# A three-layer attention block: a new order of the work within a step on every engine, and the third layer in two offset groups of heads

### Which function is being tuned?

```python
x = x + tanh(g_xattn[0]) * L0_xattn(layernorm(x), ctx, ctx, mask)       # scores clipped to +-100
x = x + tanh(g_ffn[0])   * L0_ffn(layernorm(x), ...)   # f, i, g gates; c = f*c + i*g over the sequences
x = x + tanh(g_xattn[1]) * L1_xattn(layernorm(x), ctx, ctx, group_prob, mask2)  # softmax * group_prob
x = x + tanh(g_ffn[1])   * L1_ffn(layernorm(x), ...)

def L1_ffn(x):
    q, k, v = split(x @ W_qkv + b_qkv)
    attn_out = softmax(q @ k.T / sqrt(16)) @ v           # 16 heads
    gate = softmax(x @ W_gate + b_gate)
    combine = the top two of gate, zero elsewhere        # [tokens, 8]
    moe_out = sum over e of combine[e] * (x @ W_experts[e] + b_experts[e])
    return attn_out + moe_out
```

### What was edited?

The order of every engine's work in a step is new in all three layers. Layer 2 now runs as the other two do, in two groups of eight heads (`NH` units each): the first group's `second` and `products` come in the step of the sequence, the second group's in the next step; its shift is made and moved in two halves. The sums and the number of large matmuls are the same; a step of layer 2 has two more small transposes, one more small copy and one more small DMA for the shift.

```diff
+        NH = [n // 2 for n in NU]
-        shift_ready = signal("shift_ready", 2, 2, 1)
-        shift_moved = signal("shift_moved", 32, 32, 16)
+        shift_ready = signal("shift_ready", 2, 2, 2)
+        shift_moved = signal("shift_moved", 32, 32, 32)
-        def tile_of(u):
-            return u % 4 // 2, 2 * (u // 4) + u % 2
+        def tile_of(L, u):
+            width = NH[L] // 2
+            return u % NH[L] // width, width * (u // NH[L]) + u % width
...
             def second_layer(slot, m, n, l, r, p, ahead):      # GpSimd
                 if p is not None:
                     before_tanh(p)
+                if n is not None:
+                    load_group(1 - slot, n)
+                if p is not None:
                     gated_previous(p)
+                if n is not None:
+                    keys_mask(1, 1 - slot, n)
+                if p is not None:
                     after_tanh(p)
-                if n is not None:
-                    keys_mask(1, 1 - slot, n)
+                    spread_root(1, p)
+                if n is not None:
+                    rows_mask(1, n)
+                if p is not None:
+                    load_ctx(1, p)
                 if ahead is not None:
                     load_x(1, ahead)
-                if n is not None:
-                    rows_mask(1, n)
-                    load_group(1 - slot, n)
                 if p is not None:
-                    spread_root(1, p)
                     load_mask(1, p)
                 if m is not None:
                     load_residual(1, m)
-                if p is not None:
-                    load_ctx(1, p)
...
             def first_layer(slot, m, n, l, r, p):      # VectorE, its beginning
+                if r is not None:
+                    cell_rows(r)
                 if m is not None:
                     maximum(0, m, 0)
                     maximum(0, m, 1)
                     maximum(0, m, 2)
-                if r is not None:
-                    cell_rows(r)
-                if m is not None:
                     maximum(0, m, 3)
...
             def second_layer(slot, m, n, l, r, p):      # TensorE, its middle
                     tops(1, slot, m, 3, l)
+                if n is not None:
+                    keys(1, n)
                 if l is not None:
                     second(1, 1 - slot, l, 4, m)
-                if n is not None:
-                    keys(1, n)
-                if l is not None:
                     second(1, 1 - slot, l, 5, m)
                     products(1, 1 - slot, l, 2)
-                if m is not None:
-                    shift_half(1, m, n, l, 0)
-                if l is not None:
                     second(1, 1 - slot, l, 6, m)
                     second(1, 1 - slot, l, 7, m)
-                if m is not None:
+                if n is not None:
+                    vals(1, n)
+                if m is not None:
+                    shift_half(1, m, n, l, 0)
                     tops(1, slot, m, 4, l)
...
```

More of the change, by code:

```diff
@@ L811, in first_layer @@
                     exponential(0, m, 1)
-                    move_half(0, slot, m, 1)
+                if r is not None:
+                    gate(r, 0)
+                    gate(r, 1)
+                if m is not None:
                     exponential(0, m, 2)
@@ L892, in experts_body @@
[L892 to L903, removed]
-                        act.activation(comb_t[:], work[0:3 * 32, 1, 0:S], ACT.Copy).then_inc(comb_t_ready.sem, 1)
+                    exponential(2, m, 0)
@@ L1136, in first_layer @@
                     clip(1 - slot, l, 4)
+                    clip(1 - slot, l, 5)
+                    clip(1 - slot, l, 6)
+                if m is not None:
+                    shift_half(0, m, 0)
+                if l is not None:
+                    clip(1 - slot, l, 7)
+                if m is not None:
+                    maximum(0, m, 4)
+                if n is not None:
+                    queries_low(0, n)
+                if m is not None:
+                    maximum(0, m, 5)
                 if r is not None:
@@ L1290, in combine, with third_layer @@
                                   ALU.subtract).then_inc(comb_ready.sem, 1)
-            def experts_body(L, slot, m, n, l, r, p):
-                other = 1 - slot
-                for u in range(16):
-                    if m is not None:
-                        maximum(2, m, u)
-                    if u == 3 and n is not None:
-                        dve.wait_ge(xt_ready.sem, xt_ready.at(2, n))
-                        dve.tensor_tensor(turned_parts[:, other, 1], work[:, 0, :].rearrange("p (k t) -> p k t", k=KT),
-                                          turned_parts[:, other, 0].bitcast(F32), ALU.subtract).then_inc(xt_low.sem, 1)
-                    if n is not None and u == 9:
-                        queries_low(2, n)
-                if m is not None:
-                    shift(2, m)
+            def third_layer(slot, m, n, l, r, p):
+                if m is not None:
+                    maximum(2, m, 0)
+                    maximum(2, m, 1)
+                    maximum(2, m, 2)
+                if n is not None:
+                    rows_low(1 - slot, n)
+                if m is not None:
+                    maximum(2, m, 3)
+                    maximum(2, m, 4)
+                    maximum(2, m, 5)
+                    maximum(2, m, 6)
+                    maximum(2, m, 7)
+                    shift_half(2, m, 0)
+                if p is not None:
+                    stats_of(2, p)
                 if n is not None:
                     keys_low(2, n)
+                    queries_low(2, n)
+                if p is not None:
+                    normalised(2, p)
+                if m is not None:
+                    maximum(2, m, 8)
+                    maximum(2, m, 9)
+                    maximum(2, m, 10)
+                    maximum(2, m, 11)
+                    maximum(2, m, 12)
+                    maximum(2, m, 13)
+                    maximum(2, m, 14)
+                    maximum(2, m, 15)
                 if l is not None:
-                    attended(2, l)
+                    attended(2, l, tiles=(0,))
+                    attended(2, l, tiles=(1,))
                 if n is not None:
-                    values(2, other, n)
-                if n is not None:
+                    values(2, 1 - slot, n)
                     logits(n)
@@ L1450, in keys_half, with vals, vals_tile @@
                     ins.then_inc(k_made.sem, 1)
-            def vals(L, n, xp=None, m=None):
-                if m is not None:
-                    pe.wait_ge(shift_t_ready.sem, shift_t_ready.at(2, m))
+            def vals(L, n):
                 pe.wait_ge(kl_ready.sem, kl_ready.at(L, n))
-                if L < 2:
-                    ins = rows(work[:, 0, :], ctx_t, w[f"wv{L}"], tiles=1, M=S2)
-                else:
-                    for t in range(QT):
-                        ins = rows3(work[:, t, 0:D + E], t, xp, ws["wv2_gate"])
-                ins.then_inc(v_made.sem, 1)
+                rows(work[:, 0, :], ctx_t, w[f"wv{L}"], tiles=1, M=S2).then_inc(v_made.sem, 1)
+            def vals_tile(n, m, slot, t):
+                if t == 0:
+                    pe.wait_ge(kl_ready.sem, kl_ready.at(2, n))
+                elif m is not None:
+                    pe.wait_ge(shift_t_ready.sem, shift_t_ready.at(2, m, 1))
+                else:
+                    pe.wait_ge(ql_ready.sem, ql_ready.at(2, n))
+                ins = rows3(work[:, t, 0:D + E], t, turned_parts[:, slot], ws["wv2_gate"])
+                if t == QT - 1:
+                    ins.then_inc(v_made.sem, 1)
             def tops(L, slot, m, u, l=None):
@@ L1680, in first_layer @@
                     tops(0, slot, m, 2, l)
+                    tops(0, slot, m, 3, l)
+                if r is not None:
+                    turn_recurrent(r)
                 if l is not None:
+                    second(0, 1 - slot, l, 4, m)
                     products(0, 1 - slot, l, 2)
+                    second(0, 1 - slot, l, 5, m)
+                    second(0, 1 - slot, l, 6, m)
+                if n is not None:
+                    queries(0, n)
+                if l is not None:
+                    second(0, 1 - slot, l, 7, m)
+                if m is not None:
+                    tops(0, slot, m, 4, l)
                 if n is not None:
@@ L1791, in second_layer @@
                     shift_half(1, m, n, l, 1)
-                    second(1, slot, m, 3, m)
                 if l is not None:
@@ L1795, in second_layer @@
                 if m is not None:
-                    products(1, slot, m, 0)
+                    second(1, slot, m, 3, m)
                 if l is not None:
@@ new lines, in expert, with turn_combined @@
+                ins = mm3(dense[:, t, :], [xp[:, part, k, t * P:(t + 1) * P] for part in range(2)],
```

(114 more changed lines are left out.)

477 lines of the change are left out of this document (198 added, 279 removed).

### Where does the old version spend its time?

The page is one execution under the profiler, slowest core; times in us unless marked ns, Lnnn a source line. Parts: engine busy times, 40 slices in busy tenths (PEclk is TensorE's granted clock), DMA queues, the critical chain, the costliest instruction groups (busy, mean ns, idle before and its releaser), DMA issues.

```text
span 2967.9 us, 62409 instructions
## 1 busy us (share of the span) xinstructions
PE 2619.9 (88%) x18632; PEld 1984.9 (67%) x18632; DVE 2069.0 (70%) x4705; ACT 1296.9 (44%) x2788; POOL 1025.9 (35%) x1175
## 2 busy tenths in 40 slices
PE   2899999999998488888888884899999999999998
PEld 1788888888887365555665663566767666767665
DVE  5778878878876167777777774666666666666665
ACT  0344444444443133343333431455555555555554
POOL 2344434434433444444444431122222222222221
PEclk8899999999999789999999997999999999999999
DMA  4444444444442256666666652444444444444442
GB/s 124 120 127 125 113 119 127 114 122 124 117 122 63 68 150 162 159 155 152 152 160 160 159 140 76 104 106 95 93 103 103 105 105 93 96 100 107 104 100 55
DMA packets 218078, 347.33 MB, mean 117 GB/s; under 512 B 64312, under 2 KB 177120, under 8 KB 205728
## 3 DMA queue, kind: packets, MB, share of 16 engines
q1 hardware_dynamic: 181360, 250.51, 34.5%
q0 software_dynamic: 30144, 91.03, 11.6%
q10 hardware_dynamic: 6512, 5.03, 0.6%
HBM read 218.51 MB, written 124.78 MB: 116 GB/s over the span
## 4 chain that ended last, share of the span: by engine, by line
PE 66%; POOL 8%; DVE 8%; issue 8%; DMA 5%; ACT 3%; SPq 0%; POOLq 0%; DVEq 0%; ACTq 0%
PE dense L1366 19%; PE score L1366 17%; PE work L1366 13%; PE o_ps L1366 10%; DMA ctx_t<-in_ctx_t 4%; DVE top L1012 3%; PE work L1615 2%; PE work L1378 2%; DVE y L1097 2%; DVE y L1088 1%; POOL turned_parts L523 1%; POOL by_layer L516 1%; POOL cell L518 1%; POOL by_layer L515 1%; PE work L1515 1%
## 5 line engine op out<-in xcount | busy, mean ns | idle before, releaser
L1012 DVE TENSOR_REDUCE top<-score 128x4 f32<-128x480 f32 (+1 forms) x1024 | 664.7, 671 | 405.8 <-PE score L1366 397.7
L729 ACT ACTIVATE probs<-score 128x512 f32<-128x512 f32 (+1 forms) x768 | 444.1, 598 | 324.4 <-PE score L1366 322.7
L1366 PE MATMUL score<-k_stack,q_stack 96*128 96x240 f32 (+1 forms) x1536 | 482.8, 391 | 31.1 <-DVE top L1012 20.8
L1366 PE MATMUL dense<-parts_w,turned_parts 128*128 128x512 f32 (+1 forms) x1920 | 487.0, 373 | 0.5 <-DVE att L1082 0.5
L1366 PE MATMUL score<-q_stack,k_stack 100*120 100x256 f32 (+1 forms) x2048 | 451.8, 315 | 10.4 <-DVE top L1012 9.7
L1366 PEld LDWEIGHTS score<-q_stack,k_stack 100*120 100x120 f32 (+1 forms) x2048 | 322.4, 187 | 148.6 <-issue 68.7
L1366 PEld LDWEIGHTS score<-k_stack,q_stack 96*128 96x128 f32 x1536 | 298.3, 196 | 108.1 <-DVE top L1012 63.8
L1366 PEld LDWEIGHTS dense<-parts_w,turned_parts 128*128 128x128 f32 x1920 | 325.1, 189 | 44.7 <-issue 0.7
L1366 PE MATMUL dense<-turned_parts,parts_w 128*128 128x256 f32 x2304 | 320.4, 289 | 21.2 <-POOL turned_parts L523 20.7
L1366 PEld LDWEIGHTS dense<-turned_parts,parts_w 128*128 128x128 f32 x2304 | 291.8, 192 | 29.7 <-POOL turned_parts L523 27.5
L1366 PE MATMUL o_ps<-probs,vx 128*32 128x256 f32 (+1 forms) x3072 | 240.3, 392 | 1.1 <-ACT probs L721 1.0
(11 more groups left out here) (174 smaller groups left out, 4405.2 us busy)
## 6 DMA issues: line engine op xcount, KB each, us to landing
q_d<-qhl SPq DMA_DIRECT2D x192, 256.0 KB, 2.3
q_stack<-q_d SPq DMA_DIRECT2D x96, 512.0 KB, 4.8
q_stack<-q_d SPq DMA_DIRECT2D x96, 256.0 KB, 5.5
k_stack<-k_d SPq DMA_DIRECT2D x192, 128.0 KB, 7.4
k_stack<-k_d SPq DMA_DIRECT2D x384, 60.0 KB, 5.2
x_d<-y SPq DMA_DIRECT2D x64, 256.0 KB, 2.2
x_in<-x_d POOLq DMA_DIRECT2D x64, 256.0 KB, 3.7
x_res<-x_d POOLq DMA_DIRECT2D x64, 256.0 KB, 3.7
```

The source lines that it names most:

```text
L729: act.activation(at, score[0:KQ[L], u % 2, :], ACT.Exp, scale=SCALE).then_inc(probs_ready.sem, 1)
L1012: dve.tensor_reduce(top[:, t, heads * j:heads * (j + 1)], score[:, u % 2, 0:heads * keys].rearrange("p (h k) -> p h k", h=heads), AX.X, AL ...
L1366: return pe.matmul(dst, lhs, rhs, start=start, stop=stop, skip_group_check=True)
```

### How fast was the old version?

| | |
|---|---|
| median of 3 runs | 2989.26 us (2984.36 to 2999.96) |
| the profiled execution's own time | 2969.6 us |
| its span in the profile | 2967.9 us |
| PE / PEld / DVE busy | 2619.9 / 1984.9 / 2069.0 us |
| ACT / POOL busy | 1296.9 / 1025.9 us |
| mean granted TensorE clock | 0.971 of full speed |

### What was predicted before the run?

The prediction took TensorE to bound all three layers, with only its idle time to be won. Its terms, 58 + 10 + 22 + 6 = 96 us off 2989, gave 2893 us, with a range of 2815 to 2960 us.

### Did it help?

The kernel now needs 6.2% less time.

| | before | after |
|---|---|---|
| median | 2986.81 us (2983.32 to 2999.96, 4 runs) | 2803.14 us (2802.62 to 2810.87, 4 runs) |
| profiled execution, its span | 2969.6 us, 2967.9 us | 2810.87 us, 2809.2 us |
| PE / PEld / DVE busy | 2619.9 / 1984.9 / 2069.0 us | 2558.6 / 1978.1 / 2010.1 us |
| ACT / POOL busy | 1296.9 / 1025.9 us | 1301.4 / 1030.3 us |
| mean granted TensorE clock | 0.971 | 0.967 |

The ratio is 0.9385, with a 95% interval of 0.9364 to 0.9406: 184 us less by the medians, where 96 us had been forecast.

The account below looks back on a forecast made before the run.

Parts of the forecast that it names:

- Layer 2: forecast 6 us: In layer 2, spreading maxima and exponentials saves 16 us, less perhaps 10 us in the closing step: net 6 us.
- half of the named waits: In layer 2, spreading maxima and exponentials over the step saves half the named waits, 16 us over 32 steps.
- The 10 us forecast for the end of the layer: In layer 2, the last sequence's second group runs alone in the closing step, costing perhaps 10 us.
- Layer 0: forecast 22 us: In layer 0, waits for the cell's rows and first gate, 38 us over 32 steps, shrink; 22 us counted.
- the 16 us that the prediction took off for a denser front part: In layer 0, VectorE pacing TensorE in the step's front part gives back 16 us of the 38 us.
- Layer 1: forecast 68 us: In layer 1, 58 us from the key projection's wait for the context's load and 10 us from smaller waits.
- The main term: In layer 1, the key projection's 1.8 us a step wait for the context's load vanishes: 58 us over 32 steps.
- The 10 us for smaller waits: In layer 1, less delay per step may shrink some of the smaller waits too: 10 us allowed.
- The way to a slower kernel: TensorE loses 1.5 us more a step in layers 0 and 2, layer 1 gains 58 us: near 3030 us; slower: 0.07.

### Why was the prediction right in its direction and wrong in its size?

The forecast was 96 us less; 184 us were measured, outside its range. What set the outcome: layer 2's step fell from 33.51 to 30.84 us (83 us by the profiles; 84 us when layer 2 alone was changed), layer 0's from 27.90 to 26.59 us (41 us), and layer 1 gave the rest, 52 to 57 us at a like clock. TensorE does the same large matmuls in all three. What went is time in which it stood, and nearly half of that in layer 2: there the waits for VectorE's maxima and ScalarE's exponentials were larger than the idle time of the profile shows, as PE's busy time a step fell too, from 32.3 to 30.8 us, with the same large matmuls.

**Layer 2: forecast 6 us, measured 83. This step failed.** The prediction took the idle time between matmuls, 33 us of 900 in the profile before, as all that could be won, counted half of the named waits of 1.0 us a step (16 us), and took 10 us off for the end of the layer. In fact the whole idle time went, 1.2 us a step or 38 us, and PE's busy time itself fell:

```profile
1900.00:2700.00 800.00, 770.43 (x5013) 554.99 (x5014) 540.42 (x1303) 431.95 (x985) 199.99 (x187) 1.00 0.44 100
```

These 770.43 us of 800 at 33.51 us a step are 32.3 us, and 898.82 of 900 after the change at 30.84 are 30.8 us, at a granted clock of 1.00 in both. The work had not shrunk, there are even two more small transposes. So about 1.5 of the 2.67 us a step had been waiting that the profile counted as busy, since the ends of matmuls are modelled. (By the median steps, 34.08 and 31.13 us, it is 1.7 of 2.95.) The Trainium skill, "Perfetto Trace Analysis", section "Tensor Engine Instruction (MATMUL, LD_WEIGHTS)", says that the start of a TensorE instruction is recorded and its end is estimated from its size; this trace agrees, with the 1.5 us of busy time that vanished. So the waits are read here from start to start. In the timeline of PE in the kernel before, in the middle of a step of layer 2:

```profile
2325.08 0.73 PE L1366 MATMUL score<-k_stack,q_stack 96*128 96x512 f32 x2
2326.27 0.50 PE L1366 MATMUL score<-k_stack,q_stack 96*128 96x512 f32 x1 [0.46 <-DVE top L1012]
2326.61 1.56 PE L1366 MATMUL dense<-parts_w,turned_parts 128*128 128x512 f32 x6
2328.29 0.39 PE L1500 MATMUL work<-ident,shift_hl 128*32 128x128 f32 x2
2329.09 1.09 PE L1630 MATMUL dense<-ident,att_t 128*128 128x128 f32 x8 [0.42 <-ACT att_n L870]
```

and the like pieces after the change:

```profile
2306.43 0.74 PE L1380 MATMUL score<-k_stack,q_stack 96*128 96x512 f32 x2
2307.00 0.90 PE L1380 MATMUL work<-parts_w,turned_parts 128*128 128x264 f32 x6
...
2314.83 1.57 PE L1380 MATMUL dense<-parts_w,turned_parts 128*128 128x512 f32 x6
2316.33 1.07 PE L1380 MATMUL o_ps<-probs,vx 128*32 128x256 f32 x16
2317.33 0.39 PE L1528 MATMUL work<-ident,shift_hl 128*16 128x128 f32 x2
2317.47 0.94 PE L1380 MATMUL dense<-parts_w,turned_parts 128*128 128x512 f32 x3
```

From the start of the two score matmuls to the next start are 1.19 us before and 0.57 us after: 0.62 us lost, of which the profile names 0.46. The six expert matmuls take 1.68 against 1.50 us: 0.18 us lost, none named. The turn of the shift takes 0.80 against 0.14 us: 0.66 us lost, 0.42 named. These three places of one step are 1.5 us, of which the profile names 0.9 and hides 0.6.

The mechanism, as read from these orders and timelines, is one of filling. Before, the shift's round trip through ScalarE and a DMA had to be covered by other matmuls: a block of experts, the turn of the attended rows and the values, 6.6 us from 2326.27 to 2332.88 without one score. Those matmuls were then missing between the units of the two runs of 16, where each use of a score bank waits for a maximum of 688 ns or an exponential of 601 ns. With two groups, the scores of one group cover the shift of the other, and the experts spread over the step. Two measurements carry this. With maxima and exponentials of layer 2 cut to half of their columns the kernel before gained 1.38 us a step and the kernel after 0.45, so 0.9 us a step of the gain hang on their length. And with just four half experts pulled out from between five exponentials of the new layer 2, the kernel lost 1.58 us a step again, 2854.6 instead of 2803.1 us. The part at the middle of the step, about 0.8 us, is read from the starts and was not isolated, and what makes up the remaining 1 us stays open. Nor did a run separate the two groups from the new filling. The 10 us forecast for the end of the layer, where the last group runs alone, did not show: the last output comes 17.0 us behind the one before it in the kernel before and 16.8 us in the kernel after. The first output came 5.7 us later, counted from the last one of layer 1.

**Layer 0: forecast 22 us, measured 41.** The waits named were right, 17.7 us for the cell's rows and 12.4 us for the first gate in 25 steps, 1.2 us a step, and both are gone. The term was mis-sized by the 16 us that the prediction took off for a denser front part in which VectorE would set the pace: the step fell by 1.31 us, a little more than the two waits, and PE idles 6 us of 700. That VectorE was busy 80% of the time before (76% after) did not mean that its work stands in PE's way. No run isolated this layer.

**Layer 1: forecast 68 us, 58 for the context's load and 10 for the rest; measured 39 in the pair of profiles, 52 to 57 at a like clock** (731.8 us with 16 us at the lower clock, 675.1 and 680.1 us with 9 and 7). The main term held: the wait of 1.8 us a step is gone, and with the load put last again a wait of 1.9 us a step came back and the kernel took 3017.0 us. The 10 us for smaller waits were wrong. A new wait came in their place, 1.4 us a step in the profile after and 0.9 us in the one with 9 us at the lower clock, for the small DMA of the shift. TensorE now makes the keys earlier and turns the shift later, so the large loads of the stacks start 0.5 us ahead of the shift's DMA (median) instead of 0.7 us behind it. Sending the shift ahead again removed the wait and shortened the layer by only 1 to 6 us at a like clock, since handovers with VectorE and ScalarE hold the step nearly as long; the kernel gained 15 us by the medians, 2788.0 us.

**The way to a slower kernel** that the prediction named was 1.5 us more of waiting a step in layers 0 and 2, set by VectorE. Nothing of it showed: both steps fell, by 1.31 and 2.67 us.

### What carries over to other kernels?

Where a profile models the ends of an engine's instructions, measure a wait by the distance from start to start against the shortest distance between the same two neighbours, not by the idle column; here the idle time of 33 us in 900 stood for a gain of more than twice as much. When two engines hand a double buffer back and forth, count the filler that stands between two uses and spread it; four half experts in one block instead of between the exponentials cost 1.58 us a step here. Price one load's place in a queue together with what it will stand ahead of: the same order of one context load cost 1.8 us a step in the old order and 6.4 us in the new one.

### What did the runs show of the hardware?

A small DMA pays for the large ones ahead of it. The shift's DMA moves 16 KB from SBUF to SBUF on ScalarE's queue. From its issue to the last landing of its semaphore these are the medians over layer 1, by its distance to the issue of the 512 KB load on SyncE's queue:

| the shift's DMA goes out | steps, kernel | to landing |
|---|---|---|
| 1.4 us ahead of the 512 KB load | 27, shift sent earlier | 2.2 us |
| 0.7 us ahead | 23, before | 2.2 us |
| together (0.0 us) | 15, old layer 1 beside the new layer 2 | 5.2 us |
| 0.5 us behind, ahead of the 256 KB load | 27, after | 4.8 us |
| 1.1 us behind, behind the 256 KB load too | 27, context's load last | 7.4 us |

The Trainium skill, "DMA: Bandwidth & Descriptors", section "Issuing engines are not separate DMA queues", says that transfers started by different engines run on the same 16 DMA engines and mix; these traces agree, with 2.2 against 7.4 us.

The granted clock turns a stop into more than its length. With the context's load last, the two stops in layer 1 take 1.9 and 3.5 us a step where the kernel after has one of 1.4 us, 4.0 us more, and the step grew by 6.4 us. PE's idle time grew by 3.6 us a step. Its busy time, for the same matmuls, grew by 2.8 us, from 20.1 to 22.8 us, with 244 of the layer's 891 us at the lower level against 34 of 693. How much of the layer runs at the lower level also differs between executions: with the same old code of layer 1, one stop of 1.8 us a step went with 16, 63 and 68 us at the lower level in three profiles, and with up to 24 us of difference in the layer's time.
